# Graph network with LSTM windows and attention: first attention rounds placed between the last LSTM steps, fp32 scores, x loaded in growing parts

**Profiler page.** The page is one execution under the profiler, slowest core; times in us unless marked ns, Lnnn a source line. Parts: engine busy times, 40 slices in busy tenths (PEclk is TensorE's granted clock), DMA queues, the critical chain, the costliest instruction groups (busy, mean ns, idle before and its releaser), DMA issues. The chain is left out here.

```text
span 614.3 us, 13108 instructions
## 1 busy us (share of the span) xinstructions
PE 541.4 (88%) x3911; PEld 436.2 (71%) x3911; DVE 464.3 (76%) x1303; ACT 454.4 (74%) x1090; POOL 318.3 (52%) x376
## 2 busy tenths in 40 slices
PE   2999997988999999999999927899889998899873
PEld 2899985655777898888777715777666776667652
DVE  1467763887778778877657634899999999999883
ACT  2578855887767657757676534899999999999992
POOL 1455541656444424233214256467777777777636
PEclk9999998999999999999999965999999999999997
DMA  7700000000000000000000001001111111111101
GB/s 231 227 3 2 0 2 1 1 1 1 1 0 1 1 2 1 0 1 0 2 0 1 0 0 36 19 27 37 43 44 34 34 34 40 45 34 35 45 18 35
DMA packets 18344, 15.92 MB, mean 26 GB/s; under 512 B 1248, under 2 KB 15488, under 8 KB 18304
## 3 DMA queue, kind: packets, MB, share of 16 engines
q1 hardware_dynamic: 17664, 15.14, 7.9%
q10 hardware_dynamic: 640, 0.28, 0.2%
HBM read 7.03 MB, written 4.19 MB: 18 GB/s over the span
## 5 line engine op out<-in xcount | busy, mean ns | idle before, releaser
L842 ACT ACTIVATE prob<-prob,neg_max 128x256 f32<-128x256 f32 x256 | 127.1, 499 | 4.3 <-DVE neg_max L891 3.4
L395 ACT ACTIVATE gate<-bank,bias_half 128x512 f32<-128x512 f32 (+2 forms) x164 | 107.8, 673 | 10.2 <-DVE hid L508 8.4
L520 PE MATMUL bank<-h_hi,w_hi 128*128 128x512 f32 (+2 forms) x230 | 92.8, 404 | 6.8 <-ACT gate L395 4.1
L321 POOL TENSOR_TENSOR ax_lo<-hid,ax_hi 128x512 fp32r<-128x512 f32 (+2 forms) x32 | 47.1, 1473 | 96.6 <-DVE ax_hi L512 96.6
L891 DVE CUSTOM_DVE_ANT_0 prob<-bank,masked 128x256 f32<-128x256 f32 x256 | 93.7, 413 | 1.5 <-PE bank L976 1.5
L521 PE MATMUL bank<-h_lo,w_hi 128*128 128x512 f32 (+2 forms) x230 | 91.5, 398 | 0.0
L522 PE MATMUL bank<-h_hi,w_lo 128*128 128x512 f32 (+2 forms) x230 | 91.1, 396 | 0.0
L321 POOL TENSOR_TENSOR h_lo<-hid,h_hi 128x512 fp32r<-128x512 f32 (+2 forms) x34 | 54.0, 1587 | 68.6 <-DVE h_hi L512 68.6
L508 DVE SCALAR_TENSOR_TENSOR hid<-gate,h1b 128x512 f32<-128x512 f32 (+2 forms) x66 | 53.9, 817 | 41.5 <-ACT h1b L402 21.0
L402 ACT ACTIVATE h1b<-cell 128x512 f32<-128x512 f32 (+2 forms) x66 | 39.7, 614 | 54.7 <-DVE cell L498 41.5
L990 PE MATMUL bank<-ident,prob 128*128 128x128 f32 x512 | 72.6, 278 | 2.4 <-DVE probT L899 1.7
(11 more groups left out here) (109 smaller groups left out, 1328.7 us busy)
## 6 DMA issues: line engine op xcount, KB each, us to landing
y_in<-res SPq DMA_DIRECT2D x32, 128.0 KB, 2.0
out_dram<-result SPq DMA_DIRECT2D x32, 128.0 KB, 1.8
res<-in_x_dram SPq DMA_DIRECT2D x1, 512.0 KB, 7.1
adj_nat<-in_adj_dram SPq DMA_DIRECT2D x1, 256.0 KB, 3.7
wqkv<-in_L_gnn_W_dram SPq DMA_DIRECT2D x1, 192.0 KB, 6.0
wg<-in_L_gnn_Wg_dram ACTq DMA_DIRECT2D x2, 64.0 KB, 5.1
bg_rows<-in_L_gnn_bg_dram ACTq DMA_DIRECT2D x2, 64.0 KB, 7.1
res<-in_x_dram SPq DMA_DIRECT2D x3, 0.5 KB, 12.3
```

Of the source, the lines that this page charges most:

```text
L321: pool.tensor_tensor(dst, full, hi.bitcast(F32), ALU.subtract).then_inc(lo_done[slot], 1)
L395: act.activation(gate[:, slot, g, w], bank[:, slot * GATES + g, w], ACT.Tanh, bias=b, scale=1.0 if g == 2 else 0.5).then_inc(gate_done[slo ...
L520: pe.matmul(out_ap, lhs_hi, rhs_hi, start=start, stop=False)
L842: ins = act.activation(p, p, ACT.Exp, scale=-1.0, bias=neg_max[:, slot, col:col + 1], accum_out=prob_sum[:, slot, col:col + 1])
```

**Old kernel.**

- time, median of 3: 617.84 us (617.48 to 618.79)
- the profiled execution, its own time: 616.47 us
- its span in the trace: 614.3 us
- PE busy: 541.4 us (88%)
- DVE busy: 464.3 us (76%)
- ACT busy: 454.4 us (74%)
- POOL busy: 318.3 us (52%)

**Reference program.**

```python
h = relu(einsum('ts,bsh->bth', adj, x @ Wg0 + bg0))
h = relu(einsum('ts,bsh->bth', adj, h @ Wg1 + bg1))
for p in range(1, 5):                       # LSTM over windows of p tokens
    nw = T // p
    last = lstm_last(Wih[p-1], Whh[p-1], bih[p-1], bhh[p-1], windows(h, p))
    h = h.at[:, arange(nw) * p + (p - 1), :].set(last)
x = layernorm(x + h)
q, k, v = heads(x @ W)
attn = softmax(q @ k.T / sqrt(32) + mask(adj == 0))
out = layernorm(x + attn @ v)
```

**Patch.**

- The tiles and semaphores that both blocks need live outside of the blocks. Some of them reuse space: `hsum` is the old `adjT`, the staged `y_in` is `adj_nat`, and so on.
- While the last pair of LSTM units (p = 4, batches 16 to 31) runs, the four compute engines and the DMA queue also run work of the attention rounds -5 to -1 for the batches 0 to 4, placed behind given LSTM steps by `early(position)`: sum and transpose h, add to x, moments, normalise, stage, transpose, and q and k of batch 0. This uses PSUM bank 7. To free it, slot 1 of that pair evaluates its gates in another order, and its output gate shares bank 1 of the slot with the forget gate.
- The second block starts at round 0 with the scores of batch 0. Sixteen matmuls of no effect stand on PE at the end of the first block.
- q and k are kept as one fp32 copy in place of a hi and a lo part; the scores are one fp32 matmul per head and chunk in place of three fp32r ones, and the DVE subtraction for the lo part is gone.
- x is loaded in parts of 4, 8, 16 and 36 chunks in place of 8, 16, 16 and 24; the third and the fourth are issued when the first and the second have landed. ACT rounds the second unit of x earlier, PE runs `adj_x(1)` ahead of round 0's loop, and matmuls of no effect stand around the adjacency transposes.
- One ScalarE table set, `exp_and_others`, is loaded at the start in place of two.

```diff
-            X_CUTS = [0, 8, 24, 40, CH]
+            X_CUTS = [0, 4, 12, 28, CH]
...
+            ORDER_SHARED = [1, 2, 0, 3]
+            SPARE = 7
+
+            def shares(p, seq, slot):
+                return (p, seq, slot) == (SKIPS, ITERS[SKIPS] - 1, 1)
...
+            def bank_of(p, seq, slot, g):
+                return slot * GATES + (1 if g == 3 and shares(p, seq, slot) else g)
...
 # lstm_steps
+                                if (p, seq) == (SKIPS, ITERS[SKIPS] - 1):
+                                    early(t * 2 + slot)
...
 # sync
                 for k in range(len(x_loaded)):
+                    if k >= 2:
+
+                        sp.wait_ge(x_loaded[k - 2], 16)
                     sp.dma_start(res[:, X_CUTS[k]:X_CUTS[k + 1], :],
                                  x_v[:, X_CUTS[k]:X_CUTS[k + 1], :]).then_inc(x_loaded[k], 16)
...
+                for n in range(3):
+                    sp.wait_ge(y_normed, n + 1)
+                    sp.dma_start(y_in[:, n % 2], tokens_of(n)).then_inc(y_staged[n % 2], 16)
...
 # gpsimd
+                def sum_parts(n):
+                    h_b, l_b = parts_of(n)
+
+                    for slot in range(2):
+                        pool.wait_ge(lo_done[slot], steps_before(SKIPS, 1, 0))
+                    wait(pool, s_hT, n - 1)
+                    pool.tensor_tensor(hsum[:, n % 2].unsqueeze(1), h_b, l_b, ALU.add).then_inc(s_hsum, 1)
...
+                def early(position):
+                    if position in (0, 2):
+                        sum_parts(position)
+                        sum_parts(position + 1)
+                    if position in (3, 4):
+                        normalise(position - 3)
+                    if position == 4:
+                        sum_parts(4)
+                    if position == 7:
+                        normalise(2)
...
 # scalar
+                act.preload_act_table_set("exp_and_others")
...
+                def early(position):
+                    if position == 7:
+                        act.wait_ge(s_yT, 1)
+                        act.wait_ge(s_y, LEAD)
+                        act.activation(yT[0][:], bank[:, SPARE, 0:T], ACT.Copy).then_inc(yT_made, 1)
+
+                lstm_steps(gates, cell_tanh, early)
+                act.wait_ge(s_qk, 1)
+                act.activation(qk[0][:], bank[:, SPARE, :], ACT.Copy).then_inc(qk_made, 1)
...
 # vector
+                def early(position):
+                    if position in (2, 4):
+                        add_tokens(position - 2)
+                        add_tokens(position - 1)
+                    if position == 3:
+                        token_moments(0)
+                        token_moments(1)
+                    if position == 6:
+                        add_tokens(4)
+                        token_moments(2)
...
+                lstm_steps(cell_state, hidden_state, early)
+                token_moments(3)
...
 # tensor, at the start
+                pe.wait_ge(ident_made, 2)
+                keep_busy(6)
                 pe.wait_ge(adj_loaded, 16)
...
                 last.then_inc(adj_t, 1)
+                keep_busy(10)
...
 # tensor, last LSTM units
+                    late = [order[-1]] if shares(p, seq, slot) else []
+                    for g in order[:len(order) - len(late)]:
+                        from_token(g, False)
+                    pe.wait_ge(hi_done[slot], n)
+                    pe.wait_ge(lo_done[slot], n)
+                    for g in order[:len(order) - len(late)]:
+                        from_hidden(g).then_inc(pre_done[slot], 1)
+                    for g in late:
+                        pe.wait_ge(gate_done[slot], g0 + 1)
+                        from_token(g, False)
+                        from_hidden(g).then_inc(pre_done[slot], 1)
+
+                def early(position):
+                    if position == 6:
+                        pe.wait_ge(y_staged[0], 16)
+                        pe.wait_ge(s_y, LEAD - 1)
+                        for c in range(C):
+                            last = pe.transpose(bank[:, SPARE, c * P:(c + 1) * P], y_in[:, 0, c, :], ident[:])
+                        last.then_inc(s_yT, 1)
+                    if position in (2, 4, 6):
+                        first = position - 2
+                        for n in range(first, min(first + 2, LEAD)):
+                            pe.wait_ge(s_hsum, n + 1)
+                            wait(pe, s_y, first)
+                            o = T if n == LEAD - 1 else (n - first) * T
+                            for c in range(C):
+                                last = pe.transpose(bank[:, SPARE, o + c * P:o + (c + 1) * P],
+                                                    hsum[:, n % 2, c * P:(c + 1) * P], ident[:])
+                            last.then_inc(s_hT, 1)
+                    if position == 7:
+                        pe.wait_ge(wq_scaled, 1)
+                        pe.wait_ge(yT_made, 1)
+                        pe.wait_ge(s_y, LEAD)
+                        for j in range(2):
+                            last = pe.matmul(bank[:, SPARE, j * T:(j + 1) * T], wqkv[:, j * D:(j + 1) * D],
+                                             yT[0][:], start=True, stop=True)
+                        last.then_inc(s_qk, 1)
+
+                        pe.wait_ge(gate_done[0], gates_before(SKIPS, ITERS[SKIPS], 0))
+                        for _ in range(16):
+                            pe.matmul(bank[:, 0, 0:P], ident[:], ident[:], start=True, stop=True)
...
 # second block
-                for r in range(-LEAD, LOOP_FROM):
+                for r in range(LOOP_FROM):
...
-                act.preload_act_table_set("natural_log_exp_and_others")
...
-                        act.activation(qk_hi[:, nxt], bank[:, PSUM_QKV, :], ACT.Copy).then_inc(qk_hi_made, 1)
+                        act.activation(qk[nxt][:], bank[:, PSUM_QKV, :], ACT.Copy).then_inc(qk_made, 1)
...
-                    if here(r + 1):
-                        dve.wait_ge(qk_hi_made, r + 2)
-                        wait(dve, s_scores, r)
-                        dve.tensor_tensor(qk_lo[:, nxt], bank[:, PSUM_QKV, :], qk_hi[:, nxt].bitcast(F32),
-                                          ALU.subtract).then_inc(qk_lo_made, 1)
...
-                            for q, key in ((qk_hi, qk_hi), (qk_hi, qk_lo), (qk_lo, qk_hi)):
-                                for h in range(HEADS):
-
-                                    rows = slice(h * HD, (h + 1) * HD)
-                                    last = pe.matmul(bank[:, h, c * T:(c + 1) * T],
-                                                     q[rows, slot, c * P:(c + 1) * P], key[rows, slot, T:2 * T],
-                                                     start=(key is qk_hi and q is qk_hi), stop=(q is qk_lo))
+                            for h in range(HEADS):
+
+                                rows = slice(h * HD, (h + 1) * HD)
+                                last = pe.matmul(bank[:, h, c * T:(c + 1) * T],
+                                                 qk[slot][rows, c * P:(c + 1) * P], qk[slot][rows, T:2 * T],
+                                                 start=True, stop=True)
...
+                scores(0, 0)
                 batch_rounds(pe, batch_round)
```

More of the change, by code:

```diff
@@ L86, in graph_kernel, with tokens_of, chunk_of, parts_of @@
         wqkv_loaded = sem("wqkv_loaded")
+        adjT = sb("adjT", [P, C, T], F32)
+        bg0_adj = sb("bg0_adj", [P, T], F32)
+        graph_rows = sb("graph_rows", [P, 4, D], F32)
+        wg0, wg1, bg0_rows, bg1_rows = (graph_rows[:, k] for k in range(4))
+        hsum = adjT
+        stats = sb("stats", [P, 2, 2 * C, 6], F32)
+        moments = sb("moments", [P, 2, 2 * C, 2], F32)
+        eps_col = sb("eps_col", [P, 1], F32)
+        neg_half = sb("neg_half", [P, 1], F32)
+        var_eps = sb("var_eps", [P, 2 * C], F32)
+        y_centred = sb("y_centred", [P, C, D], F32)
+        rstd = sb("rstd", [P, 2 * C], F32)
+        y_in = adj_nat[:].rearrange("p s (c d) -> p s c d", d=D)
+        yT = [bg0_adj]
+        qk = [graph_rows[:].rearrange("p k d -> p (k d)")]
+        s_hsum = sem("s_hsum")
+        s_hT = sem("s_hT")
+        s_y = sem("s_y")
+        y_stats = sem("y_stats")
+        y_normed = sem("y_normed")
+        consts_set = sem("consts_set")
+        moments_made = sem("moments_made")
+        var_eps_made = sem("var_eps_made")
+        y_centred_made = sem("y_centred_made")
+        rstd_made = sem("rstd_made")
+        s_yT = sem("s_yT")
+        yT_made = sem("yT_made")
+        s_qk = sem("s_qk")
+        qk_made = sem("qk_made")
+        wq_scaled = sem("wq_scaled")
+        y_staged = [sem(f"y_staged{s}") for s in range(2)]
+        LEAD = 5
+        def tokens_of(n):
+            return res[:, bass.ds(n * C, C), :]
+        def chunk_of(n, c):
+            return res[:, bass.ds(n * C + c, 1), :]
+        def parts_of(n):
```

(80 more changed lines are left out.)

66 lines of the change are left out of this document (25 added, 41 removed).

**Estimate beforehand.** It took PE to bound the LSTM at the handover and ACT the steady round. Handover 13, clock 2.5, steady rounds 5 and start 3.5 us sum to 24 us, so 594 us, range 588 to 600 us.

**After the run.** The edit saved 3.7% of the run time.

The changed kernel takes 595.05 us (median of 4, 593.18 to 597.52); the kernel before took 617.66 us in the same comparison. The ratio is 0.9633 with a 95% interval of 0.9593 to 0.9673. The profiled execution took 593.18 us and its span is 591.4 us, against 614.3 us before.

What follows compares the result with a forecast made beforehand.

Steps and rivals of the forecast that it cites:

- Moving the filling rounds: Handover from LSTM to attention: filling work goes under the PE-bound LSTM, first exponential at about 364 us, 13 us gained.
- The gap as a serial chain, not a matter of clock: Handover: 22 us hold only the last cell update, block change and five filling rounds, serial over POOL, PE, DVE, staging DMA.
- The ramp: First attention rounds: with PE kept busy across the handover they run at full clock, not 0.50; some 2.5 us gained.
- The steady round: Steady attention rounds: ACT's 0.38 us idle for the q and k products shrinks, 0.2 us a round, 5 us over about 27.
- The step that failed: Steady round: without the 0.69 us subtraction and with shorter scores, PE reaches the q and k products earlier; 0.2 us a round.
- The start: Kernel start, 4.93 us wait for x: smaller first part, warm clock and second unit pulled ahead give about 3.5 us.
- The way to the other side: Scores on PE: eight serial fp32 matmuls at 0.26 us and more, plus LSTM stalls, about 622 us; chance of slower 0.03.

**Why the prediction was right in its sum and wrong in some of its steps.**

The time was forecast as 594 us, 588 to 600, and is 595.05 us. The cause of the 22.6 us is not one but three parts of the change, of about equal weight. Built up one after the other on the kernel before (617.3 us in that comparison), dropping the lo part of q and k with its DVE subtraction gives 609.51 us, the new start of x on top of it 603.21 us, and the filling rounds moved between the last LSTM steps, with 16 matmuls of no effect that hold the clock behind them, 595.05 us: 7.8, 6.3 and 8.2 us.

**Moving the filling rounds (forecast 13 us to the first exponential, with 2 us lost to the added work on PE): right in kind, slightly over-sized.** Against the trace that the forecast was read from, the gap from the last gate to the first exponential fell by 13.6 us and the LSTM grew by 1.4 us, 12.2 us net. The forecast had 6.5 us from the last LSTM product to the first exponential; it took 8.5 us (353.67 to 362.15), 2.0 of them from the start of the scores. Between two kernels that differ in the placing, in the 16 matmuls and in one table load in the idle gap, the gap falls from 20.6 to 7.4 us, but the LSTM grows from 255.2 to 258.2 us: 10.2 us net in the traces, 8.2 us in the medians. Without the 16 matmuls the changed kernel takes 598.34 us, so the placing by itself is worth 4.9 of the 8.2 us.

The LSTM took 255.2 to 256.8 us in the six traces with the old placing, and 258.2 and 259.7 us in the two with the new one: by the means the loss is 2.8 us, where the forecast had 2. The timeline of the changed kernel shows where, at the first transposes of the moved work (the last line is POOL's):

```profile
322.48 0.40 PE L668 MATMUL bank<-ax_hi,w_lo 128*128 128x512 f32 x1
323.21 0.44 PE L826 MATMUL bank<-ident,adjT 128*128 128x128 f32 x2 [0.34 <-POOL adjT L394]
324.39 0.44 PE L826 MATMUL bank<-ident,adjT 128*128 128x128 f32 x2 [0.74 <-POOL adjT L394]
324.59 0.49 PE L666 MATMUL bank<-h_hi,w_hi 128*128 128x512 f32 x1
...
321.53 2.81 POOL L394 TENSOR_TENSOR adjT<-h_hi,h_lo 128x256 f32<-128x256 f32 x2
```

LSTM products that start 0.24 us apart elsewhere are here 2.11 us apart: PE stands in its own queue behind two sums that POOL makes in 2.81 us. That is 1.9 of the 3.0 us between these two traces; the transposes at two later places add 0.35 us each, and 0.4 us stay unexplained. That the last pair evaluates its gates in another order was not tested by itself.

**The gap as a serial chain, not a matter of clock: right.** The kernel before with nothing but idle PE time filled by matmuls of no effect kept the full clock up to 378 us, and its gap was still 18.6 us against 21.0.

**The ramp (forecast 2.5 us, measured 3.7): right that the clock decides it, incomplete in what sets the clock.** Without the 16 matmuls at the end of the first block, the changed kernel's clock is at 0.50 from 360 us on to some time between 370 and 374 us, its ramp (first exponential to round 3) takes 21.65 in place of 18.65 us, and it needs 598.34 us. But the same short ramp comes without any such matmuls and with the filling rounds where they were, once the subtraction is gone (18.7 us): the score matmuls then follow the copy of q and k by 0.26 us in place of 0.98, and the clock is back at 1.00 by 378 us rather than at 386 us. PE had run nearly without a gap from 372.8 us before that rise. How densely PE must work for it stays open: without the 16 matmuls PE had no gap above 0.47 us from 361.55 us on, and the clock still came back only between 370 and 374 us. That the clock hangs on PE's activity at all agrees with what the Trainium skill says in "TensorE: Matmul & The Clock Gate", section "What's actually happening": the array is throttled by default, and activity releases it. Moving the filling away takes that activity away as well, so the 16 matmuls are needed to keep what the subtraction alone had already given.

**The steady round (forecast 5 us over the rounds, measured 4.1): wrong in its reason, so near in size by luck.** The step that failed is that the scores get shorter on PE, that PE reaches the q and k products earlier, and that ACT's wait for them falls. That wait rose: over the last 29 rounds it came to 7.4 us in the kernel before and to 10.2 us in the changed one.

The scores did not get shorter. The eight score matmuls took 1.15 us from the start of the first to the end of the last, and the twenty-four fp32r ones before 0.99 us. Over the full array, two fp32 instructions of 256 columns took 0.87 us of PE's time (0.43 us each) and an fp32r product of 256 columns 0.12 us, so one fp32 matmul costs more than three products. The Trainium skill ("FP8 and Floating Point Precision", section "TensorE Precision Notes") has true fp32 as four passes through the array; the trace comes near it, with 0.43 against 0.12 us.

And an earlier end of the scores would not have helped, since PE waits for ACT behind them. The timeline of the kernel before and that of the changed one show ACT's second probT copy of a round, the scores, and the output product:

```profile
501.98 0.57 ACT L850 ACTIVATE probT<-bank 128x512 f32<-128x512 f32 x1
...
501.69 0.39 PE L976 MATMUL bank<-qk_hi 32*128 32x256 f32 x4 [0.66 <-DVE neg_max L891]
...
502.65 1.07 PE L1047 MATMUL bank<-probT,v 128*32 128x256 f32 x16
```

```profile
487.71 0.58 ACT L1006 ACTIVATE probT<-bank 128x512 f32<-128x512 f32 x1
...
486.87 1.15 PE L1122 MATMUL bank<-qk 32*128 32x256 f32 x16 [0.27 <-DVE neg_max L1043]
488.38 1.07 PE L1191 MATMUL bank<-probT,v 128*32 128x256 f32 x16 [0.37 <-issue]
```

The output product starts 0.10 us behind the end of the copy in the kernel before (502.55 to 502.65) and 0.09 us behind it in the changed one (488.29 to 488.38); there the scores had ended before, and the profile books the wait as "issue". From the end of that copy to ACT's next copy of q and k, over the output product, the transposes and the q and k products, it is 3.32 us in both kernels (502.55 to 505.87, 481.45 to 484.77). This loop through ACT sets when the q and k products are ready, and time that ACT saves behind that copy it spends waiting for them.

What pays is the part of the round ahead of that copy. The subtraction of 0.69 us stood on DVE ahead of the maxima of the third and fourth head, and ACT waited for them. In the kernel before, the second maximum of the third head, the copy ahead of it on ACT, and the exponential that needs it, are, in two rounds one after the other:

```profile
500.86 0.08 DVE L891 DVE_READ_ACCUMULATOR2_ANT neg_max<- 128x1 f32 x1
...
500.31 0.58 ACT L850 ACTIVATE probT<-bank 128x512 f32<-128x512 f32 x1
500.98 0.51 ACT L842 ACTIVATE prob<-prob,neg_max 128x256 f32<-128x256 f32 x1
...
507.79 0.09 DVE L891 DVE_READ_ACCUMULATOR2_ANT neg_max<- 128x1 f32 x1
...
507.34 0.58 ACT L850 ACTIVATE probT<-bank 128x512 f32<-128x512 f32 x1
507.91 0.51 ACT L842 ACTIVATE prob<-prob,neg_max 128x256 f32<-128x256 f32 x1
```

And in the changed kernel:

```profile
486.39 0.09 DVE L1043 DVE_READ_ACCUMULATOR2_ANT neg_max<- 128x1 f32 x1
...
486.25 0.58 ACT L1006 ACTIVATE probT<-bank 128x512 f32<-128x512 f32 x1
486.72 0.50 ACT L998 ACTIVATE prob<-prob,neg_max 128x256 f32<-128x256 f32 x1
```

Before, the exponential starts 0.03 to 0.04 us behind the end of the maximum, and 0.67 or 0.57 us behind the start of the copy. In the changed kernel the maximum ends 0.24 us ahead of the exponential, so that it no longer holds it up, and the exponential starts 0.47 us behind the start of the copy. So this wait cost 0.1 us in one kind of round and 0.2 us in the other. Summed over the 28 steady rounds it is 3.4 of the 4.1 us; for the rest no single wait was found. It costs time because the second probT copy, which starts the loop above, stands behind this exponential on ACT. With the subtraction dropped and the three fp32r products kept, the round is 6.84 us and the kernel takes 608.47 us. With fp32 scores and the subtraction kept, the round is 7.09 us and the kernel is slower than before, 622.90 us: there the longer scores, which start late behind DVE, do hold up the output product, which starts 0.22 us behind the copy and not 0.10. One fp32 copy is thus worth its place only because it makes the subtraction needless.

**The start (forecast 3.5 us): right in kind, and its size depends on the execution.** The first LSTM gate came at 99.5 us in the trace of the kernel before, but at 101.2 to 102.7 us in four other kernels whose start was the same, and at 96.5 to 96.7 us in all three with the new start. So the gain is 2.9 us against the one trace that the forecast was read from, 4.6 to 6.1 us against the other four, and 6.3 us by the medians. In these four, the first product of the next layer (512 columns, at about 15 us) took 0.77 us and not 0.47: the low clock of the first products lasted longer in them. With matmuls of no effect ahead of the first product, none of the three traces shows the slow first products or the spread. The wait of the first product for x fell from 4.93 to 1.41 us, but what each part of the new start gives was not tested.

**The way to the other side** was that the fp32 score matmuls of the four heads run one after another. They overlap: all eight end 1.15 us after the first one started, where eight in a row, at 0.43 us each, would be 3.5 us. The 0.26 us that the forecast set for one was too small as well: 1.03 us over the four records of the q and k products is 0.26 us, but an fp32 instruction leaves two records, so these were two matmuls.

**What to carry to other kernels.**

- Ask of a two-part representation which engine pays for the split and which waits behind it: here the third product cost PE little, and the subtraction for the lo part cost 8 us, by a maximum that came 0.1 to 0.2 us late in each round and by a gap that kept the clock low for longer.
- When filling work is moved under another stage, look for the in-order queue that will stand behind it (here 1.9 us of PE behind two sums on POOL), and for the clock: the work that is moved away is also the activity that held or released it (3.3 us here).
- Read each stage from its own events in several traces before a forecast; the start of one and the same program lay 3 us apart in two of them.

**What the runs showed of the hardware.**

- Every fp32 matmul instruction other than a transpose stands in the profile as two records, so a count or a mean duration of fp32 matmuls there is off by a factor of two: the two q and k products show as x4, the eight score matmuls as x16, the 16 matmuls of no effect as x32 in 3.73 us.
- In row groups of 32, eight fp32 matmuls of 256 columns took 1.15 us from the start of the first to the end of the last, and twenty-four fp32r ones 0.98 to 0.99 us; both overlap fourfold.
- The granted clock of the profile is shown as 1.00 from the span's start, also where 256-column fp32r products start 0.21 us apart that start 0.12 us apart later. At the start the clock is to be read from the spacing of the matmuls.
- In the LSTM of the kernel before, the product of gate and cell on DVE, with two inputs in SBUF, took 1.57 to 1.80 us where it started while a POOL operation ran, and 0.61 to 0.69 us otherwise. Where the POOL operation began during a DVE operation of two inputs, the DVE operation kept its 0.7 us. The Trainium skill ("GPSIMD Engine Reference", section "1. Specifications") says that the SBUF interfaces are shared with VectorE, with contention for DVE instructions with two SBUF inputs; the traces agree. A cast with one input slowed as well, from 0.43 to up to 1.40 us. POOL work that is moved between LSTM steps therefore also slows DVE there: beside the moved sums of the changed kernel a cast took 1.19 us.
- The changed kernel's executions range from 593.18 to 597.52 us, with mean granted clocks from 0.995 down to 0.986. Where the slower ones lose the clock was not seen, since only the fastest was profiled.
